# Attention on one core: the causal mask moves from a matrix product into the row maximum, and the values of two head pairs are multiplied together

**Profile.** One profiled execution on the slowest core, in us unless ns is written; L12 is line 12 of the kernel. 1 busy time (PEld: TensorE's weight loads), 2 busy tenths in 40 slices (PEclk: granted clock), 3 DMA queues, 4 the chain that ended last, 5 costly groups with the idle time before them and its releaser, 6 DMA issues. The chain is left out here.

```text
span 2645.1 us, 36661 instructions
## 1 busy us (share of the span) xinstructions
PE 2285.2 (86%) x12086; PEld 1782.1 (67%) x12102; DVE 1617.1 (61%) x3184; ACT 884.6 (33%) x1679; POOL 896.6 (34%) x1213
## 2 busy tenths in 40 slices
PE   6967898876688999999999999986979999994776
PEld 4645676765576888888888888875756666652444
DVE  4865999994553555555554555576933444435997
ACT  1112333332222333333232222321124444443776
POOL 2555999982270000000000000073553333312554
PEclk9988999996598999999999999997969999997999
DMA  2113000001024322333345454231000000001000
GB/s 56 61 39 159 0 0 0 0 0 42 17 104 156 145 101 104 139 112 146 128 171 188 160 191 162 99 100 41 0 2 2 2 1 1 1 2 54 20 20 23
DMA packets 58724, 181.82 MB, mean 69 GB/s; under 512 B 9038, under 2 KB 45967, under 8 KB 52128
## 3 DMA queue, kind: packets, MB, share of 16 engines
q1 hardware_dynamic: 41504, 153.61, 16.1%
q0 software_dynamic: 6272, 16.85, 2.0%
q10 hardware_dynamic: 10880, 10.49, 1.1%
HBM read 147.02 MB, written 33.64 MB: 68 GB/s over the span
## 5 line engine op out<-in xcount | busy, mean ns | idle before, releaser
L1223 PE MATMUL ex_ps_up<-ex_xT,ex_wt 128*128 128x256 f32 x2560 | 573.0, 380 | 11.8 <-DMA ex_b<-experts_b_dram 11.8
L1223 PEld LDWEIGHTS ex_ps_up<-ex_xT,ex_wt 128*128 128x128 f32 x2560 | 482.2, 190 | 82.8 <-issue 19.0
L1195 POOL DMA_INDIRECT ex_routed<-ys_dram,place x66 | 66.3, 1005 | 937.5 <-DMA ys_dram<-ex_yrow 917.7
L1311 DVE SCALAR_TENSOR_TENSOR ex_gl<-ex_ps_up,ex_wt,ex_x 128x256 f32<-128x256 f32 x320 | 140.1, 480 | 263.0 <-ACT ex_x L1264 263.0
L1223 PE MATMUL ex_ps_up<-ex_xT,shared_w 128*128 128x256 f32 x1088 | 247.0, 385 | 3.9 <-DVE ex_glc L1315 3.2
L1223 PEld LDWEIGHTS ex_ps_up<-ex_xT,shared_w 128*128 128x128 f32 x1088 | 208.7, 193 | 33.4 <-issue 4.3
L1264 ACT ACTIVATE ex_x<-ex_ps_up,ex_wt 128x256 f32<-128x256 f32 x320 | 134.1, 470 | 274.9 <-PE ex_ps_up L1223 274.9
L1269 ACT ACTIVATE ex_th<-ex_glc 128x256 f32<-128x256 f32 x228 | 95.0, 417 | 360.3 <-DVE ex_glc L1315 360.3
L1998 DVE TENSOR_REDUCE at_mx<-at_ps_s 128x2 f32<-128x516 f32 x128 | 88.8, 694 | 184.7 <-PE at_ps_s L1838 184.7
L579 PE MATMUL rec_ps_sk<-rec_T,rec_ident 128*128 128x256 f32 (+1 forms) x512 | 138.5, 432 | 67.9 <-DVE rec_T L716 67.7
L517 POOL TENSOR_TENSOR rec_nrm<-rec_ss,rec_half 128x65 f32<-128x65 f32 x16 | 172.6, 10790 | 17.8 <-DVE rec_ss L700 17.8
(11 more groups left out here) (293 smaller groups left out, 4372.5 us busy)
## 6 DMA issues: line engine op xcount, KB each, us to landing
ex_wt<-experts_dram SPq DMA_DIRECT2D x40, 2568.0 KB, 9.4
xs_dram<-rec_zero_rows SPq DMA_DIRECT2D x10, 1024.0 KB, 12.3
ex_xrow<-xs_dram SPq DMA_DIRECT2D x40, 256.0 KB, 3.0
ys_dram<-ex_yrow ACTq DMA_DIRECT2D x40, 256.0 KB, 3.0
ex_b<-experts_b_dram SPq DMA_DIRECT2D x41, 128.0 KB, 3.2
tok_xa<-tok_x_dram SPq DMA_DIRECT2D x16, 260.0 KB
tok_xr<-tok_xr_dram SPq DMA_DIRECT2D x16, 256.0 KB, 2.8
out_dram<-ff_res SPq DMA_DIRECT2D x32, 128.0 KB, 1.7
```

The source lines that it names most:

```text
L1223: last = nc.tensor.matmul(ps_up[h % 2][:, w, k, :], w13[t.w][:, c, w, k, h * P:(h + 1) * P], xT[t.b][:, c, :], start=c == 0, stop=c == 1)
L1311: last = nc.vector.scalar_tensor_tensor(gl[:, k, :], ps_up[h % 2][:, 0, k, :], b13[t.w][:, h, 0, k:k + 1], x3[:, k, :], ALU.add, ALU.mult)
```

**Starting point.**

- time, median of 3: 2643.6 us (2643.0 to 2644.96)
- profiled execution, its own time: 2646.84 us
- its span in the trace: 2645.1 us
- granted TensorE clock, mean: 0.935
- busy over the span: TensorE matmul: 86%
- VectorE: 61%
- ScalarE: 33%
- GpSimd: 34%

**Task.**

```python
def _L1_attn_ref(x, W_Q, W_K, W_V, W_O):
    NUM_HEADS = 16; D_K = 16
    Q, K, V = (proj(W_Q), proj(W_K), proj(W_V))      # [B, 16, S, 16]
    Q = _apply_rope(Q, cos, sin)
    K = _apply_rope(K, cos, sin)
    scores = jnp.einsum('bhsd,bhtd->bhst', Q, K) / jnp.sqrt(jnp.float32(D_K))
    causal = jnp.tril(jnp.ones((S, S), dtype=bool))
    scores = jnp.where(causal[None, None], scores, -jnp.inf)
    attn = jax.nn.softmax(scores, axis=-1)
    out = jnp.einsum('bhst,bhtd->bhsd', attn, V)
    out = out.transpose(0, 2, 1, 3).reshape(B, S, D_MODEL)
    return jnp.einsum('bsd,ed->bse', out, W_O)
```

**Change tried.** The mask `later_key` becomes a float32 row pattern of 258 columns, whose right end also serves the tile of 130. The product that added it is taken out; instead VectorE adds the mask and takes the maximum in one instruction, for each head and each query tile (four a slot where there were two), and writes the masked scores back to PSUM. The scores are issued head after head instead of alternating, each head with a semaphore of its own both ways. The values of two head pairs are multiplied together in every second slot, on four groups of 32 array columns; for that `pT` has four buffers instead of two. The maxima are kept as 16 columns instead of 128, and `oT` has one buffer instead of two.

```diff
-        later_key = m.sb("later_key", [P, 2, P], BF16)
+        later_key = m.sb("later_key", [P, KCOL])
-        mx = [m.sb(f"mx{b}", [P, 2, P]) for b in range(2)]
+        mx = [m.sb(f"mx{b}", [P, 2, AH]) for b in range(2)]
-        pT = [m.sb(f"pT{b}", [P, 2, 3 * P]) for b in range(2)]
+        pT = [m.sb(f"pT{b}", [P, 2, 3 * P]) for b in range(4)]
-        oT = [m.sb(f"oT{b}", [P, 2, 2, P]) for b in range(2)]
+        oT = m.sb("oT", [P, 2, 2, P])
...
-            nc.gpsimd.affine_select(out=later_key[:, :, :], in_=later_key[:, :, :], compare_op=ALU.is_ge, fill=-1e30,
-                                    base=0, pattern=[[0, 2], [-1, P]], channel_multiplier=1).then_inc(masked, 1)
+            nc.gpsimd.affine_select(out=later_key[:, :], in_=later_key[:, :], compare_op=ALU.is_ge, fill=-1e30,
+                                    base=P + 2, pattern=[[-1, KCOL]], channel_multiplier=1).then_inc(masked, 1)
...
             def scores(j, jb, r):
-                if not isinstance(j, int) or j > 0 or r > 0:
-                    pe.wait_ge(max_done, R * j + r)
-                x = [qkT[jb][64 * hh:64 * hh + K, r, :] for hh in range(2)]
                 for hh in range(2):
-                    nc.tensor.matmul(ps_s[:, hh, 0:KCOL], x[hh][:, P:2 * P], x[hh][:, 2 * P:2 * P + KCOL],
-                                     start=True, stop=False)
-                for hh in range(2):
-                    nc.tensor.matmul(ps_s[:, hh, KCOL:KCOL + P + 2], x[hh][:, 0:P], x[hh][:, 2 * P:3 * P + 2],
-                                     start=False, stop=False)
-                for hh in range(2):
-                    last = nc.tensor.matmul(
-                        ps_s[:, hh, P + 2:3 * P + 6].rearrange("p (c t) -> p c t", c=2)[:, :, 0:P],
-                        ident16[:, :], later_key[:, :, :], start=False, stop=True)
-                last.then_inc(s_done, 1)
+                    if not isinstance(j, int) or j > 0 or r > 0:
+                        pe.wait_ge(max_done, 2 * (R * j + r) - 1 + hh)
+                    x = qkT[jb][64 * hh:64 * hh + K, r, :]
+                    nc.tensor.matmul(ps_s[:, hh, 0:KCOL], x[:, P:2 * P], x[:, 2 * P:2 * P + KCOL],
+                                     start=True, stop=True)
+                    nc.tensor.matmul(ps_s[:, hh, KCOL:KCOL + P + 2], x[:, 0:P], x[:, 2 * P:3 * P + 2],
+                                     start=True, stop=True).then_inc(s_done, 1)
...
-                    last = nc.tensor.transpose(ps_m[:, 0, s, :], mx[jb][:, s, :], ident[:, :])
+                    last = nc.tensor.transpose(ps_m[0:AH, 0, s, :], mx[jb][:, s, :], ident[:, :])
...
             def values(j, jb, r):
...
                 pe.wait_ge(exp_done, R * j + r + 1)
-                g = r // 2 % 2
                 for t in range(2):
-                    for hh in range(2):
-                        h = 2 * r + hh
-                        i = h % 4
-                        cols = slice(t * P, 2 * P)
-                        last = nc.tensor.matmul(o[32 * i:32 * i + DH + 1, g, cols], vaug[jb][:, t, h, :],
-                                                pT[r % 2][:, hh, 2 * P * t:2 * P + P * t],
-                                                start=False, stop=r % 2 == 1 and t == 1, skip_group_check=True)
+                    for i in range(4):
+                        last = nc.tensor.matmul(o[32 * i:32 * i + DH + 1, g, t * P:2 * P],
+                                                vaug[jb][:, t, 2 * (r - 1) + i, :],
+                                                pT[(r - 1 + i // 2) % 4][:, i % 2, 2 * P * t:2 * P + P * t],
+                                                start=False, stop=t == 1, skip_group_check=True)
                 last.then_inc(pv_done, 1)
...
-                    if exists(j):
+                    if exists(j) and r % 2 == 1:
                         values(j, b ^ (1 if k >= LAG + 1 else 0), r)
...
             def maxima(j, jb, r):
-                dve.wait_ge(s_done, R * j + r + 1)
-                two = slice(2 * r, 2 * r + 2)
-                nc.vector.tensor_reduce(mx[jb][:, 1, two], ps_s[:, :, 0:KCOL], axis=AX.X, op=ALU.max)
-                nc.vector.tensor_reduce(mx[jb][:, 0, two], ps_s[:, :, KCOL:KCOL + P + 2], axis=AX.X, op=ALU.max)\
-                    .then_inc(max_done, 1)
+                for hh in range(2):
+                    heads = 2 * (R * j + r) + hh + 1
+                    heads = heads if isinstance(j, int) else dve.to_reg(heads)
+                    dve.wait_ge(masked, 2)
+                    dve.wait_ge(s_done, heads)
+                    for s, lo, hi in ((1, 0, KCOL), (0, KCOL, KCOL + P + 2)):
+                        last = nc.vector.tensor_tensor_reduce(
+                            ps_s[:, hh, lo:hi], ps_s[:, hh, lo:hi], later_key[:, KCOL - (hi - lo):KCOL], 1.0, -3e38,
+                            ALU.add, ALU.max, mx[jb][:, s, 2 * r + hh:2 * r + hh + 1])
+                    last.then_inc(max_done, 1)
 
             def take_out(j, bank):
-                dve.wait_ge(pv_done, R * j + 4 * bank + 4)
-                nc.vector.tensor_copy(oT[bank][:, :, :, :].rearrange("p g s t -> p g (s t)"), ps_o[:, bank, :, :])\
+                dve.wait_ge(pv_done, R // 2 * j + 2 * bank + 2)
+                if not isinstance(j, int) or j > 0 or bank > 0:
+                    dve.wait_ge(o_turned, 2 * j + bank)
+                nc.vector.tensor_copy(oT[:, :, :, :].rearrange("p g s t -> p g (s t)"), ps_o[:, bank, :, :])\
                     .then_inc(o_out, 1)
```

More of the change, by code:

```diff
@@ L1708, in _ @@
             nc.gpsimd.memset(ident[:, :], 0.0).then_inc(zeroed, 1)
-            nc.gpsimd.memset(later_key[:, :, :], 0.0).then_inc(zeroed, 1)
+            nc.gpsimd.memset(later_key[:, :], 0.0).then_inc(zeroed, 1)
             nc.gpsimd.memset(earlier_query[:, :, :], 0.0).then_inc(zeroed, 1)
@@ L1748, in key_columns @@
                 if not isinstance(j, int) or j >= 2:
-                    pool.wait_ge(s_done, R * (j - 1))
+                    pool.wait_ge(s_done, 2 * R * (j - 1))
                 nc.gpsimd.tensor_copy(qkT[jb][:, :, 2 * P:KCOL],
@@ L1763, in values @@
                 if not isinstance(j, int) or j >= 2:
-                    pool.wait_ge(pv_done, R * (j - 1))
+                    pool.wait_ge(pv_done, R // 2 * (j - 1))
                 else:
@@ L1827, in scores @@
                     pe.wait_ge(columns_done, j + 1)
-                if not isinstance(j, int) or j > 0 or r > 0:
-                    pe.wait_ge(max_done, R * j + r)
-                x = [qkT[jb][64 * hh:64 * hh + K, r, :] for hh in range(2)]
                 for hh in range(2):
-                    nc.tensor.matmul(ps_s[:, hh, 0:KCOL], x[hh][:, P:2 * P], x[hh][:, 2 * P:2 * P + KCOL],
-                                     start=True, stop=False)
-                for hh in range(2):
-                    nc.tensor.matmul(ps_s[:, hh, KCOL:KCOL + P + 2], x[hh][:, 0:P], x[hh][:, 2 * P:3 * P + 2],
-                                     start=False, stop=False)
-                for hh in range(2):
-                    last = nc.tensor.matmul(
-                        ps_s[:, hh, P + 2:3 * P + 6].rearrange("p (c t) -> p c t", c=2)[:, :, 0:P],
-                        ident16[:, :], later_key[:, :, :], start=False, stop=True)
-                last.then_inc(s_done, 1)
+                    if not isinstance(j, int) or j > 0 or r > 0:
[5 more added lines that the diff above has]
+                                     start=True, stop=True).then_inc(s_done, 1)
             def turn_maxima(j, jb):
-                pe.wait_ge(max_done, R * j + R)
+                pe.wait_ge(max_done, 2 * R * j + 2 * R)
                 if not isinstance(j, int) or j >= 2:
@@ L1879, in values @@
             def values(j, jb, r):
-                o = ps_o[:, r // 4]
-                if r % 4 == 0:
+                bank, g = r // 4, r // 2 % 2
+                o = ps_o[:, bank]
+                if g == 0:
                     pe.wait_ge(pc_done, j + 1)
@@ L1885, in values @@
                     if not isinstance(j, int) or j > 0:
[L1886 to L1889, removed]
+                        pe.wait_ge(o_out, 2 * (j - 1) + bank + 1)
+                    for c in range(2):
+                        heads = slice(8 * bank + 4 * c, 8 * bank + 4 * c + 4)
+                        nc.tensor.matmul(o[:, c, :], vdiag[jb][:, heads, :], pc[:, :], start=c == 0, stop=False,
                                          skip_group_check=True)
                 pe.wait_ge(exp_done, R * j + r + 1)
-                g = r // 2 % 2
                 for t in range(2):
-                    for hh in range(2):
-                        h = 2 * r + hh
-                        i = h % 4
-                        cols = slice(t * P, 2 * P)
-                        last = nc.tensor.matmul(o[32 * i:32 * i + DH + 1, g, cols], vaug[jb][:, t, h, :],
-                                                pT[r % 2][:, hh, 2 * P * t:2 * P + P * t],
```

(11 more changed lines are left out.)

**Estimate beforehand.** The prediction took TensorE to bound attention, VectorE's extra work counting only where TensorE waits for it. Its terms, -27 - 42 + 33 + 8 = -28 us, gave 2615 us, 2592 to 2636 in 8 of 10 cases.

**Effect.** Change in run time: -1.7%.

The changed kernel takes 2597.8 us (four runs, 2595.99 to 2605.14) against 2643.4 us: a ratio of 0.9832, 95% interval 0.9812 to 0.9852, faster by 45.6 us or 1.7%. Its profiled execution took 2605.14 us, its span is 2603.3 us and its mean granted TensorE clock 0.923.

What follows compares the result with a forecast made beforehand.

Steps and rivals of the forecast that it cites:

- three of its four terms: Attention stage: mask product removed -27 us, values of two slots together -42, scores head after head +33, VectorE waits +8.
- the forecast had 42: Values, four heads side by side: two slots cost what one did, up to 64 x 0.76 = -49 us, taken as -42.
- the mask product was taken at 0.21 us a slot, 27 us: Mask product on TensorE removed: 0.21 of 0.32 us saved in each of 128 slots, -27 us; the rest stays as gap.
- +33 us for scores issued head after head: Score products no longer alternating: 0.39 us a slot becomes about 0.55, 0.78 at worst; +20 to +50 us, taken as +33.
- +8 us for waits on VectorE: VectorE's four instructions fit the mean slot; second head's scores may wait in slots that also divide or copy out, +8 us.
- +6 us: Mask product removed, -27 us, and scores issued head after head, +33 us, taken together.
- The slower end that it feared: Fused instruction at a third of the multiply's rate: VectorE sets the pace, kernel about 2667 us; chance of slower 0.11.

**Why the prediction came out inside its range, with three of its four terms wrong.**

**The main cause.** The change takes work from TensorE in two ways, and they collide. With only the mask moved into VectorE's instruction the kernel took 0.9805 of its time before, 52 us less, at least as much as the whole change; with only the values of two pairs multiplied together 0.9869, 35 us less. Both together give 0.9832, 45 us less, and not 87: about 42 us are lost. A slot is one pair of heads of one image. Multiplying the values in every second slot leaves the slots between only 1.4 to 1.6 us from scores to scores. VectorE's chain there is longer: from the first score product to the end of both heads' maxima it takes 2.0 us, of which the four instructions that add the mask and take the maximum (fused, for short) are 1.4, and 0.25 more where a division stands ahead of them. So in the next slot the second head's scores begin 0.63 us after the first head's, and no longer beside them. Four such delays an image are 2.5 us, which fits the 2.4 us an image that are lost at full clock. TensorE's idle time shows only part of it, 4.8 us of 100, because one head's product alone counts as busy. With the second half of each values product one slot later (and VectorE's copy of the output behind the maxima) the kernel took 0.9728, 72 us less: no idle time for maxima was left, and the second head's delay fell from 0.63 to 0.16 or 0.41 us. With the copy moved alone it took 0.9823, so the copy's place does not explain the waits by itself.

**Confirmed: what leaves TensorE counts, and four streams share it.** The forecast took TensorE as what sets the pace, with 100 us busy of 100, unless it comes to wait for VectorE, and took the values of two slots to cost what one did. Attention shrank by 40.7 us, the spans by 41.8. Two slots' values take 0.78 us, where one took 0.76, which would be 64 x 0.74 = 47 us if every slot were full; the forecast had 42. With the values alone an image takes 23.2 us instead of 26.14, over the 14 images with full slots 41 us. The forecast left out the end of the stage: with values in every second slot it takes 36 us at a clock of 0.68 instead of 28 at 1.00, both in the changed kernel and with the values alone, and 28 at 1.00 with the mask alone. That gives 8 us back.

**Wrong in size: the mask product was taken at 0.21 us a slot, 27 us.** The forecast took the rest of the 0.32 us between its start and the next scores as a gap that would stay. The gap went with the product, and so did time ahead of it, since the next products now begin 0.06 us after the small score products, where the mask product began 0.16 after them: from the first score to the first turned score took 0.71 us before and takes 0.28 to 0.29 now, 0.42 us a slot, 54 us in 128 slots. An image with the mask alone moved takes 22.66 us, against 26.14, which is 0.43 a slot. The product used all 128 rows of the array, the scores before it 48 and those after it 64, a half for each head. The Trainium skill, TensorEngine Tiling (Array Packing), section Key Properties, says that a change of the tiling mode drains TensorE. No run here shows it by itself: the 0.42 us, twice what the forecast took, are not parted into a drain and the product.

**Wrong: +33 us for scores issued head after head.** The forecast held that the two heads' products would run side by side only if they alternate in the program. They run side by side either way: in slots that wait for nothing, both heads' large products start 7 ns apart (2139.024 and 2139.031 us), although the first head's small product stands between them in the program; where they alternate, 3 to 4 ns apart. With the heads alternating again, the kernel with the mask alone took 0.9812 of the time before, and head after head 0.9805: no difference. The Trainium skill, TensorEngine Tiling (Array Packing), section Key Properties, also says that tiles work independently, and the 7 ns agree.

**Wrong in size: +8 us for waits on VectorE.** The forecast compared VectorE's 1.5 us and some reads with a mean slot of 3.2 us, found that it fits, and put 8 us without a working on waits in slots that also divide or copy. Its price for the instructions was right (0.44 and 0.33 us for an instruction, 0.14 for a read, mostly beside the next instruction). But the slots are not equal: the ones without values shrank to 1.4 to 1.6 us, and what counts is VectorE's chain of 2.0 to 2.3 us against the time from one slot's scores to the next one's, not against the mean. The waits came after every slot without values, not only where VectorE divides. Without a collision an image would take 26.14 - 2.94 - 3.48 = 19.7 us, by the two halves measured alone; it takes 22.1 at full clock. That is about 2.4 x 14 = 34 us, and the dips of the clock in the middle of the stage add 7.5 in the profiled execution.

**So the total lies in the range by luck as much as by the mechanism.** For mask and order together the forecast had +6 us, where the mask alone gained 52; for waits it had +8, where the collision took 42; for the values -42, where alone they gained 35. These errors, 58 us one way and 34 and 7 the other, leave the 17 us between the forecast of 2615 us and the 2597.8 measured. The slower end that it feared, the fused instruction at a third of the multiply's rate, did not come: 0.44 us for 258 columns, against the multiply's 0.43 for 256. Its price of 3.1 us for four instructions did not follow from its condition either: three times 2 x (0.43 + 0.29) us is 4.3.

**What to carry to other kernels.**

When work moves to an engine that is idle on the mean, compare its whole chain, from the product that feeds it to the hand-over back, with the shortest distance between two hand-overs after every other edit, not with the mean: the saving on one engine is what shortens the other's deadline. Two edits that are each worth 35 to 52 us may together give 45; measure each alone, and where they collide, spread the work over the slots before giving up either. And price the removal of a product by the distance between the starts of its neighbours: here 0.42 us a slot went, where the forecast had taken 0.21. Idle time of the engine that sets the pace is not the whole cost of a wait: products that ran side by side and now run one after the other hide it.

**What the runs showed of the hardware that was not expected.**

TensorE's products on different halves of the rows did not start in the order of the program: the third of four started at 2139.031 us, the second at 2139.248. The Trainium skill, TensorE: Matmul & The Clock Gate, section The mechanism, says that products start and end strictly in order; here the recorded starts differ, for products on two groups of rows.

The granted clock fell to its lower level, 1.2 GHz, in the middle of the stage only in kernels in which TensorE sat idle for maxima (the changed one, and the one with only the copy moved, 0.95): busy 248.0 of 260 us at 0.96 in the changed kernel, though the longest single wait was 0.4 us:

```profile
2030.00:2290.00 260.00, 248.04 (x2301) 170.87 (x2300) 155.27 (x802) 130.96 (x205) 104.56 (x322) 0.96 0.01 2
```

It was busy 255.8 of 260 at 1.00 with the values alone, 259.7 or more of 260 at 1.00 with the mask alone and with the split values. That the waits bring the clock down fits all of these runs, but no run put waits into a kernel with nothing else changed, so it is not shown.

VectorE read the accumulator of one fused instruction while the next one ran: both begin at 2122.68 us. So four of them, 2 x (0.44 + 0.33) us and four reads of 0.14, in sum 2.1 us, took 1.37 us from 2122.33 to 2123.70, against 0.69 + 0.42 = 1.11 us for the two plain maxima that they replaced.
